# The last chunk of a gated expert network is finished inside the attention stage, and the network's first steps wait only for the constants they read

### What does this kernel compute?

```python
xn = _layernorm(x)
x = x + _L0_attn_ref(xn, ...) + _L0_ffn_ref(xn, ...)
...
# _L0_ffn_ref, after the choice of tokens for each expert
h = jnp.einsum('ebld,edf->eblf', xg, w1) + b1[:, None, None, :]
h = jax.nn.gelu(h, approximate=False)
out = jnp.einsum('eblf,efd->ebld', h, w2) + b2[:, None, None, :]
outs = jnp.zeros_like(x).at[b_idx, seq_ids].add(out)
z = x + outs
mu = z.mean(-1, keepdims=True)
var = ((z - mu) ** 2).mean(-1, keepdims=True)
return (z - mu) / jnp.sqrt(var + LN_EPS) * gamma + beta
...
# _L0_attn_ref
dot = jnp.einsum('bqhs,bkhs->bhqk', queries, keys)
attn = jax.nn.softmax(dot, axis=-1)
out = jnp.einsum('bhqk,bkhs->bqhs', attn, values).reshape(b, t, e)
return out @ W_unify + b_unify
```

### Which lines change?

The last chunk's normalising (VectorE) and its gamma, beta and sum (GpSimd) move into the attention stage, in a class `Tail`; the first stage then waits itself for the last load of x. The filled round is removed from attention, and the counts of its semaphores are shifted by it. In the expert network, TensorE waits for the mask and for `EXP` only ahead of the matmul that reads them, and for the parts of b2 at the end of chunk 0; `EXP` and b1 have a semaphore of their own, b2 arrives in one DMA, ScalarE casts the first rows before it makes the masks, and VectorE makes their low part, which GpSimd did.

```diff
...
+        tail.tiles(X, Z, MV, STD, RSTD, ROWS)
...
-            sp.dma_start(Z[:, :, :].rearrange("p j c -> p (j c)"), consts[:, EXPAND:EXPAND + MF * P]).then_inc(b_in, 16)
+            sp.dma_start(Z[:, :, :].rearrange("p j c -> p (j c)"), consts[:, EXPAND:EXPAND + MF * P]).then_inc(first_in, 16)
...
-            for g in range(P // E0):
-                sp.dma_start(B2[g * E0:(g + 1) * E0, :], b2).then_inc(b_in, 16)
+            sp.dma_start(B2[:, :], b2.unsqueeze(0).to_broadcast([P // E0, E0, C])).then_inc(b_in, 16)
...
             sp.wait_ge(ops_in, 15 * 16)
+            sp.wait_ge(x_in, 16 * NCH)
...
-            prepare(0, 0)
             pool.wait_ge(setup_done, 4)
             chunks(pool, body)
-            link.start((NCH - 1) * 3)
-            add(NCH - 1)
...
+                        if isinstance(n, int) and n == 0 and j == 0:
+                            pe.wait_ge(setup_done, 2)
...
+                    if first and m == 0:
+                        pe.wait_ge(masks_ready, 2)
+                        pe.wait_ge(setup_done, 1)
...
-            pe.wait_ge(setup_done, 2)
             for n in range(NCH):
                 body(n, n % 2, n == 0, n == NCH - 1)
...
+                nc.scalar.copy(XH[k][:, :, :], XNT[:, :, bass.ds(n * CH, CH)]).then_inc(xh_ready, 1)
                 for chunk, mask in ((MB[k], MASKS[1]), (MO[k], MASKS[0])):
                     nc.scalar.activation(chunk[:, :], mask[:, :], ACT.Copy, scale=CST[:, bass.ds(DIAG8 + n, 1)])\
                         .then_inc(masks_ready, 1)
-                nc.scalar.copy(XH[k][:, :, :], XNT[:, :, bass.ds(n * CH, CH)]).then_inc(xh_ready, 1)
...
-            dve.wait_ge(b_in, BIASES)
+            dve.wait_ge(xh_ready, 1)
+            nc.vector.tensor_tensor(XL[0][:, :, :], XNT[:, :, 0:CH], XH[0][:, :, :].bitcast(F32), ALU.subtract)\
+                .then_inc(xl_ready, 1)
+            dve.wait_ge(first_in, 32)
             nc.vector.tensor_copy(EXP[:, :, :].rearrange("p m q -> p (m q)"), Z[:, :, :].rearrange("p j c -> p (j c)"))\
                 .then_inc(setup_done, 1)
+            dve.wait_ge(b_in, BIASES)
...
             statistics(NCH - 1)
-            normalise(NCH - 1)
...
+class Tail:
...
+    def normalise(self, nc, dve, links):
+        link = links.chain(dve)
+        dve.wait_ge(self.std_ready, NCH)
+        link(nc.vector.reciprocal(self.RSTD[:, :], self.STD[:, :]))
+        for j in range(TC):
+            ins = nc.vector.tensor_scalar(self.Z[:, j, :], self.Z[:, j, :], self.MV[:, j, 0:1], self.RSTD[:, j:j + 1],
+                                          ALU.subtract, ALU.mult)
+        ins.then_inc(self.z_ready, 1)
+        links.close(link)
+
+    def add(self, nc, pool):
+        link = Chain(pool, self.chain, (NCH - 1) * 3)
+        pool.wait_ge(self.z_ready, NCH)
+        rows = [self.ROWS[:, r, :].unsqueeze(1).to_broadcast([P, TC, C]) for r in range(2)]
+        for row, op in zip(rows, (ALU.mult, ALU.add)):
+            link(nc.gpsimd.tensor_tensor(self.Z[:, :, :], self.Z[:, :, :], row, op))
+        xs = self.X[:, (NCH - 1) * TC:NCH * TC, :]
+        pool.wait_ge(self.x_in, 16 * NCH)
+        link(nc.gpsimd.tensor_tensor(xs, xs, self.Z[:, :, :], ALU.add))
...
-            sp.wait_ge(filled, 1)
-            sp.dma_start(den_scratch[0:2, 4 * CH:7 * CH], PR[0:2, 12:15, :].rearrange("p a w -> p (a w)"))\
-                .then_inc(ones_in, 16)
-            sp.wait_ge(vfilled, 4)
+            sp.wait_ge(vfilled, 3)
...
-            fills = [(ZERO[:, :, :], 0.0), (VH[1][:, :, :, :], 1.0), (EMPTY[:, :, :], 0.0),
+            fills = [(ZERO[:, :, :], 0.0), (EMPTY[:, :, :], 0.0),
...
+            tail.add(nc, pool)
             pool.sem_inc(max_out, 48)
...
+                if g == 0 and u == 7:
+                    pe.wait_ge(ones_in, 32)
...
-                        if (half, j) in BLOCKS[u % 2]:
+                        if (half, j) in BLOCKS[u % 2] and (g or u):
...
-            pe.wait_ge(ones_in, 48)
-            pe.wait_ge(filled, 1)
-            pe.wait_ge(vfilled, 2)
-            for n in range(4):
-                nc.tensor.matmul(OP[32 * n:32 * n + 32, :], VH[1][:, 0, 0, :], PR[:, 12 + n, 0:CH // 2], start=True, stop=False)
...
-                            if u == 0 and t == 3:
-                                copy_parts(r % 2, i * NQ + r // 2, 4 + g * U)
+                            if u == 0 and t == 3 and g:
+                                copy_parts(r % 2, (g - 1) // 2, g * U)
...
-            nc.vector.memset(PR[:, 12:16, :], 1.0).then_inc(filled, 1)
...
+            tail.normalise(nc, dve, links)
...
```

More of the change, by code:

```diff
@@ L617, in ffn0_phase @@
 def ffn0_phase(nc, x, b1, b2, gamma, beta, b_unify, consts, CST, MASKS, W1, W2, X, XNT, lead, q_scratch, k_scratch, v_scratch,
-               max_scratch, links):
+               max_scratch, tail, links):
     MF, NS, NH = F0 // P, 4, 2
@@ L629, in ffn0_phase @@
         B2S = [ph.sb(f"b2_{part}", [P, C], F32R) for part in ("high", "low")]
-        ROWS = ph.sb("gamma_beta_bias", [P, 3, C])
         EXP = ph.sb("expand", [P, MF, P], F32R)
@@ L635, in ffn0_phase @@
         GH, GL = (ph.sb(f"gelu_{part}", [P, NS, CH], F32R) for part in ("high", "low"))
+        ROWS = ph.sb("gamma_beta_bias", [P, 3, C])
         Z = ph.sb("z", [P, TC, C])
@@ L644, in ffn0_phase @@
         OP = [[ph.ps(f"out{k}_{h}") for h in range(2)] for k in range(2)]
-        b_in, setup_done = links.inputs, ph.sem("expand_b2_rows_ready")
+        b_in, setup_done, first_in = links.inputs, ph.sem("expand_b2_rows_ready"), ph.sem("expand_and_b1_in")
         h_ready, g_done, gh_done, gl_done, part_done, z_summed = (
@@ L649, in ffn0_phase @@
         masks_ready, xh_ready, xl_ready = ph.sem("masks_ready"), ph.sem("xn_high_ready"), ph.sem("xn_low_ready")
[L650 to L653, removed]
+        var_ready = ph.sem("variance_ready")
+        std_ready, z_ready, z_added, pchain, x_in = tail.std_ready, tail.z_ready, tail.z_added, tail.chain, tail.x_in
+        tail.tiles(X, Z, MV, STD, RSTD, ROWS)
+        ops_in = ph.sem("first_operands_in")
         sa_ready, sa_free, neg_ready, msplit = (ph.sem(n) for n in ("scores_q_ready", "scores_q_reduced", "neg_max_ready",
@@ L657, in ffn0_phase @@
         block = ph.block()
-        BIASES = links.expect(1 + 1 + E0 // 2 + 3)
+        BIASES = links.expect(1 + 3)
         def chunks(engine, body):
@@ L671, in _ @@
         def _(sp):
-            sp.dma_start(Z[:, :, :].rearrange("p j c -> p (j c)"), consts[:, EXPAND:EXPAND + MF * P]).then_inc(b_in, 16)
+            sp.dma_start(Z[:, :, :].rearrange("p j c -> p (j c)"), consts[:, EXPAND:EXPAND + MF * P]).then_inc(first_in, 16)
             sp.dma_start(B1[:, :], b1.rearrange("(m a) f -> (a f) m", m=MF),
-                         allow_slow_non_contiguous=True).then_inc(b_in, 16)
-            for g in range(P // E0):
-                sp.dma_start(B2[g * E0:(g + 1) * E0, :], b2).then_inc(b_in, 16)
+                         allow_slow_non_contiguous=True).then_inc(first_in, 16)
+            sp.dma_start(B2[:, :], b2.unsqueeze(0).to_broadcast([P // E0, E0, C])).then_inc(b_in, 16)
             for n, row in enumerate((gamma, beta, b_unify)):
@@ L787, in body @@
             def body(n, k, first, last):
-                pe.wait_ge(masks_ready, 2 * (n + 1))
+                if not first:
+                    pe.wait_ge(masks_ready, 2 * (n + 1))
                 if n == FROM:
@@ L843, in _ @@
             high(0, 0)
-            act.wait_ge(b_in, BIASES)
+            act.wait_ge(first_in, 32)
             chunks(act, body)
@@ L924, in _, with __init__, tiles @@
             statistics(NCH - 1)
-            normalise(NCH - 1)
             links.close(link)
+class Tail:
+    def __init__(self, sem):
+        self.std_ready, self.z_ready, self.z_added, self.chain, self.x_in = (
+            sem(f"ffn0_{n}") for n in ("deviation_ready", "z_normalised", "z_added", "pool_chain", "x_in"))
+    def tiles(self, X, Z, MV, STD, RSTD, ROWS):
+        self.X, self.Z, self.MV, self.STD, self.RSTD, self.ROWS = X, Z, MV, STD, RSTD, ROWS
+    def normalise(self, nc, dve, links):
[16 more added lines that the diff above has]
+        link(nc.gpsimd.tensor_tensor(xs, xs, self.Z[:, :, :], ALU.add))
 def attention_phase(nc, q_scratch, k_scratch, v_scratch, max_scratch, den_scratch, recip_scratch, att_scratch, DISP, lead, outs,
-                    w_unify, norm_w):
+                    w_unify, norm_w, tail, high, links):
     U, NQ, NP = 16, T // CH, HEADS // 2
@@ L941, in attention_phase @@
         sb, ps, sem = ph.sb, ph.ps, ph.sem
-        QOP = [lead.Q, sb("q_operand1", [P, T], F32R)]
-        KOP = [lead.K, sb("k_operand1", [P, T], F32R)]
-        VH = [lead.VH, sb("v_heads1", [P, NT, 2, 32])]
+        QOP = [lead.Q, high("q_operand1", [P, T], F32R)]
+        KOP = [lead.K, high("k_operand1", [P, T], F32R)]
+        VH = [lead.VH, high("v_heads1", [P, NT, 2, 32])]
         PR, DEN, RD = outs.PR, outs.DEN, outs.RD
@@ L955, in attention_phase @@
```

(63 more changed lines are left out.)

### What did one profiled run look like?

How to read it: one execution, slowest core, us unless ns; L and a number is a source line. 1 busy time by engine, 2 the same in 40 slices (tenths; PEclk the granted TensorE clock), 3 DMA queues, 4 the chain that set the end, 5 groups by cost and what they waited for, 6 DMA issues and landing times. The chain is left out here.

```text
span 3725.8 us, 78041 instructions
## 1 busy us (share of the span) xinstructions
PE 3608.3 (97%) x31366; PEld 2064.9 (55%) x31366; DVE 3209.2 (86%) x4509; ACT 2643.1 (71%) x4951; POOL 369.9 (10%) x331
## 2 busy tenths in 40 slices
PE   8799899999999999999999999999998989999998
PEld 6487444444444444444444444444445668888887
DVE  6667799999999999999999999999975757766664
ACT  3455598989888989888999888999896442223332
POOL 0123200000000000000000000000002203403323
PEclk9899899999999999999999999999999999999999
DMA  4910322021122113112202202200012000122332
GB/s 139 249 38 18 113 23 30 4 30 26 7 23 22 17 10 34 18 9 24 29 4 30 26 7 24 32 6 7 4 32 82 34 2 29 55 93 66 82 85 39
DMA packets 299888, 149.50 MB, mean 40 GB/s; under 512 B 218527, under 2 KB 278057, under 8 KB 296980
## 3 DMA queue, kind: packets, MB, share of 16 engines
q1 hardware_dynamic: 287252, 133.97, 19.4%
q0 software_dynamic: 12288, 10.70, 1.7%
HBM read 86.46 MB, written 64.18 MB: 40 GB/s over the span
## 5 line engine op out<-in xcount | busy, mean ns | idle before, releaser
L1202 ACT ACTIVATE probs<-attention_scores_t_sums 128x512 f32<-128x512 f32 x4096 | 2142.2, 597 | 246.0 <-PE attention_scores_t_sums L1126 243.8
L1126 PE MATMUL attention_scores_t_sums<-q_operand,k_operand 50*128 50x512 f32 x2048 | 702.9, 443 | 15.4 <-ACTq L1216 13.8
L1120 PE MATMUL attention_scores_q_sums<-attention_k_operand,attention_q_operand 48*128 48x512 f32 x2048 | 699.8, 439 | 0.0
L1126 PE MATMUL attention_scores_t_sums<-attention_q_operand,attention_k_operand 50*128 50x512 f32 x2048 | 698.6, 443 | 0.0
L1120 PE MATMUL attention_scores_q_sums<-k_operand,q_operand 48*128 48x512 f32 x1952 | 669.6, 440 | 0.0
L1242 DVE TENSOR_REDUCE max_parts<-attention_scores_q_sums 128x1 f32<-128x512 f32 x1008 | 639.1, 670 | 1.6 <-PE attention_scores_q_sums L1120 1.6
L1242 DVE TENSOR_REDUCE attention_max_parts<-attention_scores_q_sums 128x1 f32<-128x512 f32 x992 | 628.9, 670 | 0.0
L1235 DVE TENSOR_REDUCE max_parts<-attention_scores_q_sums 128x2 f32<-128x1024 f32 x504 | 605.7, 1202 | 8.6 <-PE attention_scores_q_sums L1120 8.5
L1136 PE MATMUL attention_o_psum_sums<-probs,attention_v_heads 128*32 128x256 f32 x8208 | 602.8, 388 | 0.0
L1136 PE MATMUL attention_o_psum_sums<-probs,v_heads 128*32 128x256 f32 x8192 | 602.1, 388 | 0.0
L1235 DVE TENSOR_REDUCE attention_max_parts<-attention_scores_q_sums 128x2 f32<-128x1024 f32 x496 | 596.8, 1203 | 0.0
(11 more groups left out here) (330 smaller groups left out, 4687.7 us busy)
## 6 DMA issues: line engine op xcount, KB each, us to landing
expert_rows<-attention_empty_rows SPq DMA_DIRECT2D x16, 516.0 KB, 5.6
v_scratch<-value_chunk SPq DMA_DIRECT2D x16, 512.0 KB, 5.4
w_whole<-in_L_ffn_ew SPq DMA_DIRECT2D x8, 1024.0 KB, 7.3
experts_w_whole<-in_L_ffn_ew SPq DMA_DIRECT2D x8, 1024.0 KB, 5.7
q_operand<-q_scratch SPq DMA_DIRECT2D x24, 256.0 KB, 4.7
k_operand<-k_scratch SPq DMA_DIRECT2D x24, 256.0 KB, 6.4
attention_q_operand<-q_scratch SPq DMA_DIRECT2D x24, 256.0 KB, 4.8
attention_k_operand<-k_scratch SPq DMA_DIRECT2D x24, 256.0 KB, 6.5
```

Source lines behind the costliest of these rows:

```text
L1120: nc.tensor.matmul(SA[:, (2 * h + j) * CH:(2 * h + j + 1) * CH], QOP[b][64 * h:64 * h + ROWS, qt * P:(qt + 1) * P], KOP[b][64 * h:64 * h + ...
L1126: nc.tensor.matmul(ST[bank_n][:, :], KOP[b][64 * h:64 * h + ROWS + 2, kt * P:(kt + 1) * P], QOP[b][64 * h:64 * h + ROWS + 2, c * CH:(c + 1 ...
L1202: nc.scalar.activation(PR[:, tile, :], ST[bank_n][:, :], ACT.Exp).then_inc(st_free, 1)
```

### What were the times without the change?

| What the profile of the kernel before says | |
|---|---|
| profiled execution, its own time | 3727.63 us |
| its span | 3725.8 us |
| PE (TensorE) busy | 3608.3 us, 97% |
| DVE (VectorE) busy | 3209.2 us, 86% |
| ACT (ScalarE) busy | 2643.1 us, 71% |
| POOL (GpSimd) busy | 369.9 us, 10% |
| mean granted TensorE clock | 0.985 |

### What did the forecast say?

TensorE, busy 97% of the span, was taken to set the pace around two idle gaps; shortening them was to gain 9 + 7.5 + 3 + 0.8, about 20 us of 3727.4, giving 3707 us, range 3701 to 3714.

### Did it help?

About level: a run takes 0.46% less time than it did.

The changed kernel takes 3710.8 us (median of five runs, 3709.91 to 3711.95) where the kernel before takes 3727.47 (3726.7 to 3730.67): ratio 0.9954, 95% interval 0.9939 to 0.9968, 16.7 us less. The profiled execution took 3709.91 us.

What follows compares the result with a forecast made beforehand.

Steps and rivals of the forecast that it cites:

- the first, 9 us for the network's start: Expert network's start, TensorE's first idle gap of 15.03 us: gain of 9 us, first term of the sum.
- the first matmuls would start 9.4 us earlier: Expert network's start: TensorE, needing only the first rows' high and low parts, starts at about 161.8, 9.4 us earlier.
- The low part on VectorE: Network's start: low part of the first rows, estimated at 1.4 us, twice the 0.69 us of a cast.
- the later biases: Expert network: handling the biases later may cost VectorE up to 1 us.
- attention would start 7.5 us earlier: Second gap, TensorE idle 13.83 us: stage ends with the load of x, so attention starts about 7.5 us earlier.
- The load's landing: End of the first stage: load of x, issued at 405.50 and taking 3.6 us, lands at about 409.3.
- leaving out the fill: Attention's start: first unit some 3 us sooner without stored ones and fill matmuls, plus about 0.8 us of products saved.
- the strongest way to no gain: Attention's 64 rounds, each 0.3 us slower when started differently, return about 3727 us; within 0.2% was given 0.05.

### Why the prediction held, and which of its steps failed

The time fell from 3727.47 to 3710.8 us because TensorE, which was busy for 3608 us in both traces, stands still for less time at two places: its first hidden matmul comes 9.8 us earlier in the expert network, its first score tile in attention comes 7.7 us sooner after the network's last matmul, and attention's first round, no longer preceded by the round filled with ones, takes 4.8 us less. That is 22.2 us, of which the network's first chunk gives back 3.9 and attention's rounds 2.7. The forecast of 3707 us, from 3701 to 3714, held the time with a gain of 20 where 16.7 came. Its mechanism was right; of its terms the first, 9 us for the network's start, was mis-sized and brought 5.9, and a loss in attention's rounds was left out of the sum. That the fill brought 1 us more than forecast made up for a part of this.

- That the first matmuls would start 9.4 us earlier, once they wait only for their own operands: right, 9.8. The low part on VectorE, estimated at 1.4 us, took 1.23, and the constants `EXP` were cast by 166.94, just ahead of the matmul that reads them at 167.30.
- That the later biases may cost VectorE up to 1 us: wrong, and the largest miss. The last row of biases was issued at 164.63, and VectorE stood 4.78 us until 171.72; the first low part of gelu, whose operands were ready at 170.63, came behind the work on the biases at 173.39, TensorE waited 2.19 us for it and then ran at a granted clock of 0.67 for five microseconds, against 1.00 in the five after that. With the work on the biases moved behind the fourth low part, that wait was gone, and the network's matmuls took 232.9 us instead of 236.5, against 232.6 in the kernel before. The Trainium skill ("TensorE: Matmul & The Clock Gate", Part 1: The HAM clock gate) says that the array runs at 1.2 GHz after idling and at 2.4 when kept busy; the trace agrees, the 0.67 being a stretch at both levels: products of 512 columns took 0.63 us up to the one at 177.32 and 0.39 us from the one at 178.28 on. The error was to count only what the biases delay at their own reader, and not what stands behind them on the same engine.
- That attention would start 7.5 us earlier, because the stage now ends with the load of x: right, 7.7. The load's landing was put at 409.3, which by its own terms, 405.50 and 3.6, is 409.1. VectorE's and GpSimd's part of the last chunk ran beside attention's first units, as forecast. With this and the removed fill alone the kernel took 3713.1 us against 3727.4, and with the network's early start alone 3723.9: the end is the larger half of the gain.
- That leaving out the fill would bring 3.8 us (3 for the earlier first unit, 0.8 for products, the 0.8 from no row): 4.8 by the trace, from the first score tile to the first split of row maxima (4.2 in the kernel with the changed end alone); the two parts were not measured apart.
- That attention's rounds might run slower, put down as the strongest way to no gain, 0.3 us in each of 64 rounds: it happened, though to a seventh of that size. 15 of the 62 stretches from round to round were 0.1 to 0.3 us longer, 2.7 us net, and not for the reason feared: with the changed end alone none was late. The kernel before with nothing but one increment of a semaphore by VectorE split in two lost 3.2 us in its rounds (2324.05 against 2320.88 us), in the same rounds as with the early start alone. The same line in the changed kernel removed every late round from the sixth on and made three late ahead of it (2321.64 instead of 2323.62 us). So the late rounds go with the place of VectorE's instructions in its program. What the chip does at these places is not shown. The Trainium skill ("Runtime: NRT & Kernel Launch", Instruction fetch mechanics) says that an engine's program arrives in blocks by DMA while it runs, and that crossing a block is mostly hidden; late steps that move with the place fit a crossing that isn't quite hidden, but no run here tells that from another effect of the place.

### What carries over to other kernels?

When a wait is moved from the front of a stage to the place where its data are read, move it on every engine: a load that one engine still waits for early holds up what stands behind it there. Here 3.9 of the 9.8 us gained in front were given back so, in waits and at a lower clock. A sum by the trace should follow each engine's queue up to its first dependent product, not only the engine with the visible gap. Where a loop is paced closely by two engines, compare its rounds one by one before calling a difference of a tenth of a per cent an effect of the change or noise.

### What did the runs show of the hardware?

One more semaphore increment on VectorE made attention's 62 stretches 3.2 us longer in the kernel before and 2.0 us shorter in the changed one, of some 2321. The late steps lie at fixed rounds, most of them about 0.13 or 0.27 us, and those that the increment makes in the kernel before are the same to 0.02 us as those of the early start alone. After 5 us in which TensorE was busy for 2.41 (its waits were 0.50 and 2.19 us), the next 5 us were granted 0.67 of the clock, and 25 matmuls ran in them, against 35 in the kernel with the biases moved. With waits of 2.89 us (the early start alone) and 2.95 us (the changed kernel with the added increment) the same products of 256 columns took 0.41 us right behind them, and 0.28 us from 178.7 and 178.5 on. A row of biases of 128 KB issued at 164.63 held its reader until 171.72, 7.1 us, where the same row took 5.3 us in the kernel before (issued at 164.51). The next load followed about 0.5 us behind it in both; ahead of it, the 512 KB load of `EXP` had been issued 2.6 us earlier instead of 5.7. What made the row slower was not tried.
